# Attention, layer norm and routed experts on one core: residual added on TensorE, last tiles regrouped, transposes moved, more late buffers

## The chip, the cores and the metric

The kernel runs on one core of a Trainium2 chip. The metric is device time in microseconds, as a median over runs; the kernel before takes 759.22 us (three runs, 757.54 to 759.63). The five engines are TensorE (PE), VectorE (DVE), ScalarE (ACT), GpSimd (POOL) and SyncE (SP). Each runs its own list of instructions in order; they meet at semaphores only.

## What is computed

The input x is 4096 rows of 256 floats (batch 4 of 1024). Two stages, each followed by a layer norm:

```
q = x Wq + bq;  kv = (x Wdown + bdown) Wup + bup;  16 heads of 16
att[t,h,g] = softmax over g of q[t,h] . k[t,g] / 4     (heads attend to heads of one token)
x  = layernorm(x + (att v) Wout + bout)
p  = softmax(x Wg^T), 8 experts; keep the best two, renormalised
x  = layernorm(x + sum over the two experts of p * (((x W1a+b1a) * sigmoid(x W1b+b1b)) Wo + bo))
```

In the kernel before, rotary embedding is left out of q and k, since it multiplies both by the same rotation and cancels in q . k of one token. All floats are 32 bit at the interface; expert products are made of bfloat16 high and low halves.

## The kernel before

**Stage 1** (span 0 to about 447 us) takes 32 tiles of 128 tokens through a software pipeline of *slots* `j`, eight to a round `m`; `at = 8m + j` counts slots. `tile_of(m, j, lag)` says which tile a step treats in a slot: tile `at - lag - 2`. Each engine goes through its own slots in the order in which `slot` lists its steps:

- SP loads x (`xtok`, ring of four) and x transposed.
- PE (lines 463 to 532): scores (`ps_s`, L474, 16 fp32 matmuls with the identity that sum the products over the head dimension), transposes of the attention output (L484), latent (L493), q (L502), kv (L508), output projection into `ps_y` (L519, closed by a bias matmul L520); then, in a slot that closes a group of four tiles, the counting matmuls L528 to L531, which wait for `member` from DVE.
- ACT: layer norm statistics (L626 to L634), `gexp` (L639), copies out of PSUM, exp (L661), q and kv copies (L668, L675), `mean_shift` and x1 (L685, L688). At slot 36 it issues the loads of `b1` and `wo`.
- POOL: the products `sprod` of q and k (L806), reciprocal root `rstd` (L816), low halves of W1 (L820), and the sends: each tile is scattered to `routed_x` twice by an indirect DMA (L772), the first time with its first expert, and after a copy (L784) with its second. Tile t's first send is in slot t+11, its second in slot t+12; tiles 28 to 31 are sent in slot 39, four firsts and then four seconds.
- DVE: residual (`res`, L931), router logits (`lraw`, L935); in a slot with j = 2 or 6 the routing of the group that ended seven slots ago (31 steps counted in `route_step`, L940 to L1048); sums, reciprocals, maxima, products with v (L974) and their reduction (L1029).

After the last group DVE makes the tables of blocks (L1071 to L1092), ACT and SP pad the tails of the expert lists, and SP waits until all sends have landed.

**Block stage** (447 to 672 us): 71 blocks of 128 routed rows. SP loads a block (six buffers, each free when the result of six blocks ago has been scattered), ACT makes the high half (L716), POOL the low half (L849), PE transposes both (L555), ACT copies them out of `ps_xt` into `xts` (L710), PE multiplies by W1 of the expert in two halves of six matmuls, gate then linear (L569), DVE adds biases and multiplies (L1107 to L1114), ACT applies the sigmoid (L722), POOL scatters (L859). In PE's slot the four transposes of block b+1 come first; then a register load of the expert of block b (`pe.value_load`), then both halves of block b.

**Late stage** (672 us to the end): SP gathers both expert results of a tile (`yg`, eight buffers), POOL adds them (`mixed_g`, L871), PE transposes (L584) into one of two banks, ACT and DVE make high and low halves (L735, L1163, two buffers each), PE multiplies by Wo into one of two banks (L596), DVE adds x1 and makes statistics (L1133 to L1156), POOL the root (L877), ACT the output (L742) for a group of four, which it stores.

Of the kernel before, what the change touches and what calls it, by code (L numbers as in the profile page):

```python
# [26 lines left out]
P = 128  # L27
# [45 lines left out]
def postln_kernel(nc, d, out):  # L73

    with ExitStack() as ctx:
# [123 lines left out]
        mixed_g = w1_raw[:, 0:1024].rearrange("p (b n) -> p b n", b=2)  # L199
        gt_hi = w1_raw[:, 1024:1536].bitcast(BF16).rearrange("p (b n) -> p b n", b=2)  # L200
        gt_lo = w1_raw[:, 1536:2048].bitcast(BF16).rearrange("p (b n) -> p b n", b=2)
# [57 lines left out]
        y_ready, res_ready, ln_step = sem("y_ready"), sem("res_ready"), sem("ln_step")  # L259
# [31 lines left out]
        NORM, LN, ROUTE = 4, 4, 31  # L291
# [7 lines left out]
        gt_bank, wo_bank = [ps_q, ps_kv], [ps_s, ps_t]  # L299
# [35 lines left out]

        def group_of(m, j, steady):

            q = m * 2 + (j - 10) // GT
            return q, ((j - 10) // GT) % 2, j % GT == 2 and (steady or 0 <= q < NG), (lambda k: steady or q >= k)
# [32 lines left out]
        def _(sp):  # L372
# [69 lines left out]
        def _(pe):  # L442
# [20 lines left out]
            def slot(m, j, steady):  # L463
# [59 lines left out]
                q, k, live, past = group_of(m, j, steady)  # L523
                if live:
                    pe.wait_ge(route_step, ROUTE * q + 23)
                    for k in range(GT):
# [3 lines left out]
                    for k in range(GT):  # L530
                        mm = pe.matmul(ps_tot, ones_b[:], member[:, k], start=(k == 0), stop=(k == GT - 1))  # L531
# [10 lines left out]
            pe.wait_ge(gexp_ready, NG)  # L542

            def block_slot(m, j, steady):

                b, jb, live, past = block_of(m, j, 2, steady)
                if live:
                    pe.wait_ge(x_hi_done, b + 1)
                    pe.wait_ge(x_lo_done, b + 1)
                    if past(1):  # L550
                        pe.wait_ge(xt_copied, b)
                    for s in range(2):
                        for c in range(NC):
                            at = (s * NC + c) * BR
                            tr = pe.transpose(ps_xt[:, at:at + P], xsplit[:, jb, s, c * P:(c + 1) * P], eye_b[:])  # L555
                    tr.then_inc(xrow_t, 1)

                b, jb, live, past = block_of(m, j, 3, steady)
                if live:
# [4 lines left out]
                    for half in (1, 0):  # L564
                        n = 0
# [7 lines left out]
                        mm.then_inc(hidden_ready, 1)  # L573

            block_slots(pe, block_slot)

            def late_slot(m, j, steady):
                t, jt, live, past = late_tile(m, j, 2, steady)
                if live:
                    pe.wait_ge(mixed, t + 1)  # L580
                    if past(2):
                        pe.wait_ge(gt_lo_done, t - 1)
                    for c in range(CH):
                        tr = pe.transpose(gt_bank[jt % 2][:, c * P:(c + 1) * P], mixed_g[:, jt % 2, c * P:(c + 1) * P], eye[:])  # L584
                    tr.then_inc(gt_ready, 1)

                t, jt, live, past = late_tile(m, j, 4, steady)
                if live:
                    pe.wait_ge(gt_hi_done, t + 1)
                    pe.wait_ge(gt_lo_done, t + 1)  # L590
                    if past(2):
                        pe.wait_ge(res3_ready, t - 1)
                    n = 0
                    for gg, w in ((gt_hi, wo_hi), (gt_lo, wo_hi), (gt_hi, wo_lo)):
                        for c in range(CH):
                            mm = pe.matmul(wo_bank[jt % 2][:, 0:D], gg[:, jt % 2, c * P:(c + 1) * P], w[:, c],  # L596
# [9 lines left out]
        def _(act):  # L606
# [5 lines left out]
            def slot(m, j, steady):  # L612
# [23 lines left out]
                q, k, live, past = group_of(m, j, steady)  # L636
                if live:
                    act.wait_ge(route_step, ROUTE * q + 5)
                    act.activation(gexp[:], gdiff[:], ACT.Exp).then_inc(gexp_ready, 1)  # L639
# [38 lines left out]
                if live:  # L678
# [3 lines left out]
                    if past(U):  # L682
                        act.wait_ge(route_step, ROUTE * (m * 2 + (j - 6) // GT - 1))
# [66 lines left out]
        def _(pool):  # L750
# [24 lines left out]
            def send_first(t):  # L775

                pool.wait_ge(route_step, ROUTE * (t // GT + 1))
# [17 lines left out]
            def slot(m, j, steady):  # L795
# [14 lines left out]
                if live:  # L810
                    b = jt % 2
                    pool.wait_ge(ln_step, LN * (t + 1))
                    if past(U):
                        pool.wait_ge(x1_ready, t - U + 1)
                        pool.wait_ge(route_step, ROUTE * (m * 2 + (j - 6) // GT - 1))
# [10 lines left out]
                t = m * U + j - 11  # L826
                if 0 <= t < T - GT:
                    send_first(t)
                if 0 <= t - 1 < T - GT:
                    send_second(t - 1)  # L830
                if t == T - GT:
# [33 lines left out]
            def late_slot(m, j, steady):  # L865
                t, jt, live, past = late_tile(m, j, 1, steady)
                if live:
                    pool.wait_ge(gathered[jt], 16 * (m + (j - 1) // U + 1))
                    if past(2):
                        pool.wait_ge(gt_ready, t - 1)  # L870
                    pool.tensor_tensor(mixed_g[:, jt % 2], yg[:, jt, 0], yg[:, jt, 1], ALU.add).then_inc(mixed, 1)  # L871
# [10 lines left out]
        def _(dve):  # L882
# [23 lines left out]
            def slot(m, j, steady):  # L906
# [15 lines left out]
                q, k, routed, _ = group_of(m, j, steady)  # L922
                at = ROUTE * q
                of_group = slice(k * GT, (k + 1) * GT)

                if live4:
                    dve.wait_ge(y_ready, t4 + 1)
                    dve.wait_ge(x_in[jt4 % GT], 16 * rounds(m, j, 4))
                    if past4(2):
                        dve.wait_ge(x1_ready, t4 - 1)  # L930
                    dve.tensor_tensor(res[:, b4], ps_y[:, 0:D], xtok[:, jt4 % GT], ALU.add).then_inc(res_ready, 1)  # L931
                    dve.wait_ge(lx_copied, t4 + 1)
                    if past4(U):
                        dve.wait_ge(route_step, ROUTE * (m * 2 + (j - 6) // GT - 1))
                    dve.tensor_tensor(lraw[:, jt4], ps_y[:, D:D + E], lx[:, jt4], ALU.add).then_inc(lraw_ready, 1)  # L935
                if routed:

                    dve.wait_ge(x1_ready, GT * (q + 1))
                    dve.wait_ge(lraw_ready, GT * (q + 1))
                    dve.tensor_tensor(lscaled, lraw[:, of_group],  # L940
                                      rstd[:, of_group].rearrange("p (t o) -> p t o", o=1).broadcast_to([P, GT, E]),
                                      ALU.mult).then_inc(route_step, 1)
                    dve.tensor_tensor(lshift[:], wg_sum.rearrange("p (o e) -> p o e", o=1).broadcast_to([P, GT, E]),
                                      mean_shift[:, of_group].rearrange("p (t o) -> p t o", o=1).broadcast_to([P, GT, E]),
# [273 lines left out]
```

## Time and profile before

| | |
|---|---|
| median of three runs | 759.22 us |
| the profiled execution | 759.44 us |
| its span, first to last instruction | 757.6 us |
| busy: PE, DVE, POOL, ACT | 632.5, 602.8, 537.5, 295.7 us |
| granted TensorE clock, mean | 0.930 of 2.4 GHz |

Times in rows are microseconds from the start of the span. A row of a timeline gives start, duration, engine, line, operation, output and inputs, how many instructions in a row were merged, and in brackets how long the engine was idle before and what ended that. "issue" there means that the engine waited for nothing that the profile shows. Tensor names are those of the memory that a tile shares: `w_raw` stands for `xsplit`, `mixed_g` and the halves of it, `sprod` for `yg` and `b1`, `vprod` for `res3`, `grow` and the output, `xtok` for `xts`, `kv` for `xrow`, `ps_o` for `ps_xt`, `lraw` and other small things. A matmul of 32-bit floats shows as two records.

### The profile page before, as it was taken

The page shows a single profiled execution, that of the slowest core. Times are in us where ns is not written, and L with a number is a line of the kernel's source. Part 1 is how long each engine was busy: PE and PEld are TensorE (multiplying, and loading weights), DVE is VectorE, ACT ScalarE, POOL GpSimd, SP SyncE. Part 2 cuts the span into 40 slices and gives each one's busy share as a digit, 9 for nine tenths or more (in the row PEclk, how much of TensorE's full clock was granted, in tenths as well). Part 3 has the DMA queues.
Part 4 walks back from the last instruction along what each step waited for, and adds up shares of the span by engine and source line. Part 5 has one row for each costly group of instructions (what it writes and reads, how often), then busy time and mean ns, then how long its engine had stood idle before and what let it go on. Part 6 is the DMA issues. An engine that isn't in the chain of part 4 may idle for free.

```text
span 757.6 us, 12457 instructions
## 1 busy us (share of the span) xinstructions
PE 632.5 (83%) x3357; PEld 448.6 (59%) x3380; DVE 602.8 (80%) x1002; ACT 295.7 (39%) x746; POOL 537.5 (71%) x461
## 2 busy tenths in 40 slices
PE   5899979989799897999972209999999999948884
PEld 3688868868677686878751104444444444427773
DVE  1299999999999999999999406787778787736884
ACT  3015343434344343434322314544454454413544
POOL 3887959899898988989861635566566666637772
PEclk9899989999999999999995559999999999978998
DMA  7210201302213112121013532434434434349952
GB/s 216 63 55 29 69 29 35 113 28 72 83 43 98 42 49 98 50 91 43 28 43 148 217 102 77 140 123 129 133 127 141 133 127 145 121 182 388 320 195 84
DMA packets 48306, 83.57 MB, mean 110 GB/s; under 512 B 6606, under 2 KB 30926, under 8 KB 47215
## 3 DMA queue, kind: packets, MB, share of 16 engines
q1 hardware_dynamic: 33038, 45.71, 19.2%
q0 software_dynamic: 8816, 27.21, 10.2%
q10 hardware_dynamic: 6384, 9.84, 3.7%
q8 instruction: 31, 0.51, 0.3%
q14 instruction: 37, 0.30, 0.1%
HBM read 49.50 MB, written 33.24 MB: 109 GB/s over the span
## 4 chain that ended last, share of the span: by engine, by line
PE 53%; POOL 18%; issue 17%; DVE 7%; DMA 2%; ACT 2%; POOLq 0%; SPq 0%; DVEq 0%; ACTq 0%
PE ps_s L474 14%; POOL sprod L806 10%; POOL routed_x L772 5%; PE ps_kv L569 4%; PE ps_t L569 4%; PE ps_q L569 4%; PE ps_p L569 4%; PE ps_s L569 4%; PE ps_y L569 4%; PE ps_s L596 3%; PE ps_o L555 2%; POOL w_lo L820 2%; DVE ps_o L1029 2%; PE ps_q L502 1%; PE ps_t L596 1%
## 5 line engine op out<-in xcount | busy, mean ns | idle before, releaser
L474 PE MATMUL ps_s<-sprod,eye 128*128 128x256 f32 x1024 | 239.7, 394 | 16.3 <-POOL sprod L806 12.6
L806 POOL TENSOR_TENSOR sprod<-qt,kv 128x4096 f32<-128x4096 f32 x32 | 229.4, 7171 | 26.0 <-ACT qt L668 14.2
L474 PEld LDWEIGHTS ps_s<-sprod,eye 128*128 128x128 f32 x1024 | 200.5, 198 | 51.5 <-POOL sprod L806 15.6
L974 DVE TENSOR_TENSOR vprod<-ps_p,kv 128x4096 f32<-128x4096 f32 x32 | 141.3, 4416 | 0.0
L1029 DVE TENSOR_REDUCE ps_o<-vprod 128x256 f32<-128x4096 f32 x32 | 141.3, 4417 | 0.0
L849 POOL TENSOR_TENSOR w_raw<-kv,w_raw 128x256 bf16<-128x256 f32 x71 | 47.1, 663 | 68.4 <-ACT w_raw L716 68.4
L859 POOL DMA_INDIRECT routed_g<-vprod,row_id x71 | 71.3, 1005 | 26.3 <-issue 19.4
L772 POOL DMA_INDIRECT routed_x<-x,posi x64 | 64.3, 1005 | 33.6 <-POOL x L784 20.2
L871 POOL TENSOR_TENSOR w_raw<-sprod 128x512 f32<-128x512 f32 x32 | 40.7, 1272 | 22.4 <-PE ps_q L584 8.9
L626 ACT ACTIVATE junk<-res 128x256 f32<-128x256 f32 x32 | 13.3, 417 | 96.9 <-DVE res L931 96.9
L555 PE MATMUL ps_o<-eye_b,w_raw 128*128 128x128 bf16 x284 | 27.8, 221 | 19.3 <-POOL w_raw L849 18.0
L710 ACT COPY xtok<-ps_o 128x512 bf16<-128x512 bf16 x71 | 41.4, 583 | 6.1 <-PE ps_o L555 4.5
L555 PEld LDWEIGHTS ps_o<-eye_b,w_raw 128*128 128x128 bf16 x284 | 21.4, 99 | 37.2 <-issue 18.9
L661 ACT ACTIVATE ps_p<-sdiff 128x256 f32<-128x256 f32 x32 | 12.4, 388 | 70.6 <-DVE sdiff L1007 70.3
L519 PE MATMUL ps_y<-wout,ot 128*128 128x264 f32 x128 | 36.1, 405 | 4.2 <-ACT ot L647 4.2
L1107 DVE TENSOR_TENSOR ps_kv<-ps_kv,sprod 128x512 f32<-128x512 f32 x24 | 16.7, 695 | 27.0 <-PE ps_kv L569 25.7
L519 PEld LDWEIGHTS ps_y<-wout,ot 128*128 128x128 f32 x128 | 24.8, 197 | 21.4 <-issue 13.5
L716 ACT CAST w_raw<-kv 128x256 bf16<-128x256 f32 x71 | 29.2, 411 | 18.7 <-DMA kv<-routed_x 18.5
L820 POOL TENSOR_TENSOR w_lo<-w_raw,w_hi 128x512 bf16<-128x512 f32 x32 | 36.3, 1151 | 0.0
L502 PE MATMUL ps_q<-wq,xt 128*128 128x264 f32 x128 | 34.7, 395 | 0.0
L647 ACT COPY ot<-ps_t 128x256 f32<-128x256 f32 x32 | 11.9, 371 | 56.2 <-PE ps_t L493 36.8
L997 DVE TENSOR_REDUCE smax<-ps_s 128x16 f32<-128x256 f32 x32 | 12.0, 376 | 27.2 <-PE ps_s L474 27.2
(186 smaller groups left out, 1221.5 us busy)
## 6 DMA issues: line engine op xcount, KB each, us to landing
sprod<-routed_g SPq DMA_DIRECT2D x32, 512.0 KB, 6.3
kv<-routed_x SPq DMA_DIRECT2D x71, 129.0 KB, 2.2
w_raw<-in_w_dram SPq DMA_DIRECT2D x8, 1024.0 KB, 5.3
xtok<-in_x_dram SPq DMA_DIRECT2D x32, 128.0 KB, 2.1
sprod<-in_b_dram ACTq DMA_DIRECT2D x8, 512.0 KB, 7.5
out_dram<-vprod ACTq DMA_DIRECT2D x8, 512.0 KB, 3.6
xt<-in_xT_dram SPq DMA_DIRECT2D x31, 128.0 KB, 2.1
routed_x<-pad SPq DMA_DIRECT2D x11, 129.0 KB, 3.8
```

The lines of the kernel that those rows point to most:

```text
L474: mm = pe.matmul(ps_s[:, 0:HG], eye[:], sprod[:, b, k], start=(k == 0), stop=(k == DH - 1))
L502: pe.matmul(ps_q[:, 0:D + E], xt[:, jt % GT, c], wq[:, c], start=(c == 0), stop=False)
L519: pe.matmul(ps_y[:, 0:D + E], ot[:, c], wout[:, c], start=(c == 0), stop=False)
L555: tr = pe.transpose(ps_xt[:, at:at + P], xsplit[:, jb, s, c * P:(c + 1) * P], eye_b[:])
L569: mm = pe.matmul(hidden_bank[jb][half][:], xts[:, jb, x, kc], w[:, bass.ds(e, 1), at:at + HID].rearrange("p o n -> p (o n)"), start=(n == ...
L772: pool.indirect_dma_start(routed_x, bass.IndirectOffsetOnAxis(ap=posi[:, q % 2, n, s:s + 1], axis=0), x1[:, t], None).then_inc(sent[s][n], 16)
L806: pool.tensor_tensor(sprod[:, b].rearrange("p d (h g) -> p d h g", h=H), qr, kr, ALU.mult).then_inc(sprod_ready, 1)
L820: pool.tensor_tensor(w1_lo[:, bass.ds(g, 1), c * 512:(c + 1) * 512].rearrange("p o n -> p (o n)"), w1_raw[:, c * 512:(c + 1) * 512], w1_hi ...
L849: pool.tensor_tensor(xsplit[:, jb, 1], xrow[:, b % 6, 0:D], xsplit[:, jb, 0], ALU.subtract).then_inc(x_lo_done, 1)
L859: pool.indirect_dma_start(routed_g, bass.IndirectOffsetOnAxis(ap=row_id[:, b % 6:b % 6 + 1], axis=0), grow[:, b % 4], None).then_inc(g_out ...
L974: dve.tensor_tensor(vprod[:].rearrange("p (h d) g -> p h d g", h=H), ps_p[:, 0:HG].rearrange("p (h o g) -> p h o g", h=H, o=1).broadcast_t ...
L1029: dve.tensor_reduce(osum, vprod[:], AX.X, ALU.add).then_inc(norm_step, 1)
```

## The change

Four things are changed.

1. DVE's residual add is gone. PE adds x by a matmul of the identity with `xtok` between the projection and its bias; ACT's first statistics step reads `ps_y` and writes `res`, and waits for `y_ready` in place of DVE's add. DVE's logits step moves behind `zsum` and waits for that ACT step. SP refills `xtok` after `y_ready`.
2. Groups to route are 0-3, ..., 24-27, 28-30 and 31 (nine in place of eight), routed in slots 10, ..., 34, 37 and 38. Tiles 24 to 27 are sent in slot 35 and 28 to 31 in slot 38, each time four firsts, then four seconds.
3. In a block's slot PE's transposes of the next block stand between the gate half and the linear half.
4. In the late stage there are four buffers of `mixed_g`, `gt_hi` and `gt_lo` (two before), three banks for the transposes and three for the Wo products (two before), and waits that go with them.

```diff
+        GROUPS = [(t, GT) for t in range(0, T - GT, GT)] + [(T - GT, GT - 1), (T - 1, 1)]
-        gt_bank, wo_bank = [ps_q, ps_kv], [ps_s, ps_t]
+        gt_bank, wo_bank = [ps_q, ps_kv, ps_o], [ps_s, ps_t, ps_y]
...  group_of(m, j, steady)
+            last = m * U + j - 7
+            for q, (first, n) in enumerate(GROUPS):
+                if first + n - 1 == last:
+                    return q, first, n, True
...  SP
-                        sp.wait_ge(res_ready, t - GT + 1)
+                        sp.wait_ge(y_ready, t - GT + 1)
...  PE, slot
                         pe.wait_ge(lraw_ready, t)
+                        pe.wait_ge(ln_step, LN * (t - 1) + 1)
...
+                    pe.wait_ge(x_in[jt % GT], 16 * rounds(m, j, 3))
+                    pe.matmul(ps_y[:, 0:D], eye[:], xtok[:, jt % GT], start=False, stop=False)
                     mm = pe.matmul(ps_y[:, 0:D + E], ones_b[:], by_split[:], start=False, stop=True)
...  PE, block_slot (transposes() holds the four transposes and their waits, unchanged)
                     for half in (1, 0):
+                        if half == 0:
+                            transposes()
...  PE, late_slot
-                    if past(2):
-                        pe.wait_ge(gt_lo_done, t - 1)
+                    if past(3):
+                        pe.wait_ge(gt_lo_done, t - 2)
...
-                    if past(2):
-                        pe.wait_ge(res3_ready, t - 1)
+                    if past(3):
+                        pe.wait_ge(res3_ready, t - 2)
...  ACT, slot
-                    act.wait_ge(res_ready, t + 1)
+                    act.wait_ge(y_ready, t + 1)
...
+                    if past(2):
+                        act.wait_ge(x1_ready, t - 1)
-                    act.activation(junk[:], res[:, b], ACT.Copy, accum_out=xsum[:]).then_inc(ln_step, 1)
+                    act.activation(res[:, b], ps_y[:, 0:D], ACT.Copy, accum_out=xsum[:]).then_inc(ln_step, 1)
...  ACT, late_slot (DVE's gt_lo and POOL's mixed_g likewise: four buffers)
-                    if past(2):
-                        act.wait_ge(wo_ready, t - 1)
-                    act.copy(gt_hi[:, jt % 2], gt_bank[jt % 2][:]).then_inc(gt_hi_done, 1)
+                    if past(4):
+                        act.wait_ge(wo_ready, t - 3)
+                    act.copy(gt_hi[:, t % 4], gt_bank[t % 3][:]).then_inc(gt_hi_done, 1)
...  POOL, slot
+                if at - 11 in range(T - 2 * GT):
+                    send_first(at - 11)
+                if at - 12 in range(T - 2 * GT):
+                    send_second(at - 12)
+                if at == T + 3:
+                    for t in range(T - 2 * GT, T - GT):
+                        send_first(t)
+                    for t in range(T - 2 * GT, T - GT):
+                        send_second(t)
-                if t == T - GT:
+                if at == T + 6:
                     for t in range(T - GT, T):
                         send_first(t)
                     for t in range(T - GT, T):
                         send_second(t)
...  DVE, slot: the residual add is gone; behind zsum:
+                if live4:
+                    dve.wait_ge(y_ready, t4 + 1)
+                    dve.wait_ge(ln_step, LN * t4 + 1)
+                    dve.wait_ge(lx_copied, t4 + 1)
...
+                    dve.tensor_tensor(lraw[:, jt4], ps_y[:, D:D + E], lx[:, jt4], ALU.add).then_inc(lraw_ready, 1)
```

## Rows read from the trace of the kernel before

**Rows 1.** Windows: stretch, its length, busy us of each engine, clock, DMA share, GB/s.
```profile
124.00:379.00 255.00, 234.49 (x1141) 190.54 (x1141) 246.71 (x374) 100.34 (x305) 232.88 (x127) 0.98 0.20 63
447.00:672.00 225.00, 206.65 (x1113) 102.99 (x1136) 167.54 (x246) 103.71 (x214) 132.79 (x213) 0.98 0.39 125
```
**Rows 2.** Lines, POOL from 110 to 310 us, then its timeline, stage 1.
```profile
L806 POOL TENSOR_TENSOR sprod<-qt,kv 128x4096 f32<-128x4096 f32 x17 | 121.9, 7172 | 8.3 <-ACT qt L668 6.4 <-issue 1.6
...
207.36 7.17 POOL L806 TENSOR_TENSOR sprod<-qt,kv 128x4096 f32<-128x4096 f32 x1
...
255.81 7.17 POOL L806 TENSOR_TENSOR sprod<-qt,kv 128x4096 f32<-128x4096 f32 x1
```
**Rows 3.** Timeline, DVE, stage 1.
```profile
198.42 0.19 DVE L957 TENSOR_REDUCE gz<-gexp 128x4 f32<-128x32 f32 x1 [0.95 <-ACT gexp L639]
...
212.27 0.41 DVE L931 TENSOR_TENSOR res<-ps_y,xtok 128x256 f32<-128x256 f32 x1
212.60 0.17 DVE L935 TENSOR_TENSOR ps_o<-ps_y,lx 128x8 f32<-128x8 f32 x1
...
260.43 0.41 DVE L931 TENSOR_TENSOR res<-ps_y,xtok 128x256 f32<-128x256 f32 x1
```
**Rows 4.** Timeline, PE, two slots of stage 1 without a gap.
```profile
267.07 7.07 PE L474 MATMUL ps_s<-sprod,eye 128*128 128x256 f32 x32
...
277.51 7.07 PE L474 MATMUL ps_s<-sprod,eye 128*128 128x256 f32 x32
```
**Rows 5.** Timeline, end of stage 1: last product, x1, routing, sends.
```profile
379.02 7.17 POOL L806 TENSOR_TENSOR sprod<-qt,kv 128x4096 f32<-128x4096 f32 x1
...
387.06 0.60 ACT L688 ACTIVATE x<-res,mean_shift,rstd 128x256 f32<-128x256 f32 x1
...
389.52 0.19 DVE L940 TENSOR_TENSOR ps_o<-ps_o,rstd 128x32 f32<-128x32 f32 x1
...
404.55 0.17 DVE L1048 CAST posi<-ps_o 128x8 uint32<-128x8 f32 x1 [0.28 <-DVE ps_o L1041]
...
423.63 0.20 DVE L940 TENSOR_TENSOR ps_o<-ps_o,rstd 128x32 f32<-128x32 f32 x1 [3.30 <-ACT x L688]
...
429.85 0.17 DVE L1048 CAST posi<-ps_o 128x8 uint32<-128x8 f32 x1 [0.65 <-DVE ps_o L1041]
...
435.39 0.96 POOL L772 DMA_INDIRECT routed_x<-x,posi  x1 [0.30 <-issue]
...
443.43 0.97 POOL L772 DMA_INDIRECT routed_x<-x,posi  x1 [0.84 <-POOL x L784]
```
**Rows 6.** Timeline, block stage: transposes L555, products L569, the copy L710.
```profile
458.23 0.39 PE L555 MATMUL ps_o<-eye_b,w_raw 128*128 128x128 bf16 x4
...
461.04 0.39 PE L555 MATMUL ps_o<-eye_b,w_raw 128*128 128x128 bf16 x4
...
493.90 0.39 PE L555 MATMUL ps_o<-eye_b,w_raw 128*128 128x128 bf16 x4
...
494.75 0.58 ACT L710 COPY xtok<-ps_o 128x512 bf16<-128x512 bf16 x1
...
518.83 0.38 PE L555 MATMUL ps_o<-eye_b,w_raw 128*128 128x128 bf16 x4 [0.56 <-issue]
...
519.80 1.03 PE L569 MATMUL ps_kv<-w_hi,xtok 128*128 x4 [0.59 <-issue]
...
662.87 0.39 PE L555 MATMUL ps_o<-eye_b,w_raw 128*128 128x128 bf16 x4
```
**Rows 7.** Timeline, PE, late stage; then line 1156: durations least, median, most.
```profile
692.16 1.04 PE L596 MATMUL ps_s<-wo_hi,w_raw 128*128 128x256 bf16 x8
...
693.91 1.04 PE L596 MATMUL ps_t<-wo_hi,w_raw 128*128 128x256 bf16 x8
...
700.48 1.04 PE L596 MATMUL ps_s<-wo_hi,w_raw 128*128 128x256 bf16 x8
...
L1156 DVE SCALAR_TENSOR_TENSOR shift<-mv,rstd x8: 145/1027/1029, 698.2 to 751.0; 128x4 f32<-128x4 f32 x8
```

More of the change, by code:

```diff
@@ L288, in postln_kernel @@
         veps3_ready, rstd3_ready, out_ready = sem("veps3_ready"), sem("rstd3_ready"), sem("out_ready")
-        NORM, LN, ROUTE = 4, 4, 31
+        NORM, LN = 4, 4
+        GROUPS = [(t, GT) for t in range(0, T - GT, GT)] + [(T - GT, GT - 1), (T - 1, 1)]
+        ROUTED = [0]
+        for _, size in GROUPS:
+            ROUTED.append(ROUTED[-1] + 23 + 2 * size)
         SPLIT = 7
@@ L334, in rounds, with group_with @@
             return m * 2 + (j - lag - 2) // GT + 1
+        def group_with(t):
+            return max(q for q, (first, n) in enumerate(GROUPS) if first <= t)
         def group_of(m, j, steady):
-            q = m * 2 + (j - 10) // GT
-            return q, ((j - 10) // GT) % 2, j % GT == 2 and (steady or 0 <= q < NG), (lambda k: steady or q >= k)
+            last = m * U + j - 7
+            for q, (first, n) in enumerate(GROUPS):
+                if first + n - 1 == last:
+                    return q, first, n, True
+            return 0, 0, 0, False
         def g_out_done(eng, b):
@@ L529, in slot @@
                         pe.matmul(ps_pos[:, k], before_b[:], member[:, k], start=(k == 0), stop=True)
-                    for k in range(GT):
-                        mm = pe.matmul(ps_tot, ones_b[:], member[:, k], start=(k == 0), stop=(k == GT - 1))
+                    for k in range(size):
+                        mm = pe.matmul(ps_tot, ones_b[:], member[:, k], start=(k == 0), stop=(k == size - 1))
                     mm.then_inc(count_ready, 1)
@@ L541, in _, with transposes @@
             pe.wait_ge(table_step, TAB)
-            pe.wait_ge(gexp_ready, NG)
+            pe.wait_ge(gexp_ready, len(GROUPS))
             def block_slot(m, j, steady):
[L546 to L556, printed above, removed]
+                def transposes():
+                    b, jb, live, past = block_of(m, j, 2, steady)
+                    if live:
+                        pe.wait_ge(x_hi_done, b + 1)
+                        pe.wait_ge(x_lo_done, b + 1)
+                        if past(1):
+                            pe.wait_ge(xt_copied, b)
+                        for s in range(2):
+                            for c in range(NC):
+                                at = (s * NC + c) * BR
+                                tr = pe.transpose(ps_xt[:, at:at + P], xsplit[:, jb, s, c * P:(c + 1) * P], eye_b[:])
+                        tr.then_inc(xrow_t, 1)
                 b, jb, live, past = block_of(m, j, 3, steady)
@@ L573, in block_slot @@
                         mm.then_inc(hidden_ready, 1)
+                else:
+                    transposes()
             block_slots(pe, block_slot)
@@ L634, in slot @@
                     act.activation(veps[:, b:b + 1], sqsum[:], ACT.Identity, bias=eps[:], scale=1.0 / D).then_inc(ln_step, 1)
-                q, k, live, past = group_of(m, j, steady)
+                q, first, size, live = group_of(m, j, steady)
                 if live:
-                    act.wait_ge(route_step, ROUTE * q + 5)
-                    act.activation(gexp[:], gdiff[:], ACT.Exp).then_inc(gexp_ready, 1)
+                    act.wait_ge(route_step, ROUTED[q] + 5)
+                    act.activation(gexp[:, 0:size], gdiff[:, 0:size], ACT.Exp).then_inc(gexp_ready, 1)
                 t, jt, live, past = tile_of(m, j, 3, steady)
@@ L981, in slot @@
                     after_waits(dve)
-                    for n in range(GT):
-                        dve.max(top[:, n], score[:, n]).then_inc(route_step, 1)
+                    for i in range(n):
+                        dve.max(top[:, i], score[:, i]).then_inc(route_step, 1)
                 if live2:
@@ L987, in slot @@
                 if routed:
-                    dve.wait_ge(route_step, at + 12)
+                    dve.wait_ge(route_step, at + 8 + n)
                     after_waits(dve)
-                    for n in range(GT):
-                        dve.max_index(topi[:, n], top[:, n], score[:, n]).then_inc(route_step, 1)
+                    for i in range(n):
+                        dve.max_index(topi[:, i], top[:, i], score[:, i]).then_inc(route_step, 1)
                 if live1:
@@ L1059, in _ @@
             dve.wait_ge(w2_in, 16 * LATE_LOADS)
-            dve.wait_ge(route_step, ROUTE * NG)
+            dve.wait_ge(route_step, ROUTED[-1])
             step = 0
```

139 lines of the change are left out of this document (64 added, 75 removed).

## The prediction

> **What bounds the kernel now.** I read the busy time by stretch first, then in each stage the timeline of the engines that looked full, then what ended their idle time. In the long middle of stage 1 the windows show three engines near full: of 255 us PE is busy 234.5, DVE 246.7, POOL 232.9 [rows 1]. Busy time does not say which one sets the pace, so I take the period of four tiles on each. POOL goes from one product to the fourth next in 48.44 us [rows 2], DVE from one residual add to the fourth next in 48.16 [rows 3], and PE does a slot in 10.44 us when nothing stops it, 41.8 for four [rows 4]. So POOL sets the pace from about 124 us on, DVE has a quarter of a microsecond in hand, and PE over 5. Before that DVE sets it: POOL's idle time ahead of its products, 8.3 us in the stretch from 110 to 310, is nearly all one wait of 6.4 us for ACT, which waits for DVE's routing; later POOL waits for nobody [rows 2].
>
> At the end of stage 1 the chain is serial: last product at 379.02, x1 of tile 27, routing of its group, then of the last group (indices `posi` at 429.85), four first sends and four second sends on POOL until 444.40 [rows 5].
>
> In the block stage PE is busy 206.7 of 225 us [rows 1]. The reader is to look at the start of each set of transposes: the shortest distance is 2.81 us (458.23 to 461.04), but from 458.23 to 662.87 there are 68 distances, 3.01 on average [rows 6]. That is 0.20 x 68 = 13.5 us in which PE stood still. The pattern of the longer stalls is one of two pieces: the transposes come late, and then the products come 0.59 late once more, though their data (the copy of one block earlier) is long there [rows 6]. In program order only a register load stands there; it cannot run ahead while PE's sequencer is held up by the transposes' wait.
>
> In the late stage two tiles stand 1.75 us apart when nothing waits (692.16 to 693.91), but four take 8.32 (692.16 to 700.48), not 7.0 [rows 7].
>
> **The change, part by part.**
>
> *Residual on PE.* DVE loses one instruction that holds it 0.33 us start to start (212.27 to 212.60) [rows 3]. ACT's statistics no longer wait for DVE, so `gexp` is less often queued behind them; the wait of 0.95 us for it in a routing slot [rows 3] may fall to about 0.3 where ACT is ahead. PE gains one fp32 matmul of 256 columns: 7.07 us for 16 of them [rows 4] is 0.44 us. Its slot becomes 10.88, four 43.5, plus about 0.4 for counting (an estimate): still 4.5 us under POOL's 48.44. So:
> - Slots 6 to 10, where DVE sets the pace: 5 x 0.33 plus 0.6 for `gexp` = 2.2 us. Bounds: 1.6 without the `gexp` part, 0 if PE, now at 10.88 a slot, takes over as the bound there.
> - Steady part: 0, because POOL executes the same list. What DVE gains turns into idle time. The cover is POOL's 48.44; if that were not the bound, the saving would be at most 0.33 x 24 = 8 us.
> - Added waits: PE's wait for ACT's read of `ps_y` is for the tile before, a slot earlier; DVE's logits wait for the same read stands ahead of the products with v, and ACT does that read first in its slot. I price both at 0; from above by the 0.95 of the `gexp` wait in each of 8 groups, 8 us, if ACT were late every time.
>
> *Regrouping and sends.* The last product starts 2.2 earlier, at 376.8. Tile 27's x1 ends 8.6 after that start (387.66 less 379.02) [rows 5], 385.4. DVE, which in the trace begins to route 1.9 us after that x1 (389.52), has by then caught up with it, since its four slots are 1.3 us shorter than before and POOL's are not. Routing lasts 15.2 us with the tile's work in between (389.52 to 404.72) [rows 5]: indices at 400.7, with 0.1 for the moved logits step. Now POOL sends eight times in one go. A first send takes 0.96 + 0.30 = 1.26 us; four second ones take 8.05 (436.35 to 444.40) [rows 5]: together 13.1, to 414.0. Queued behind them on POOL is the root for tile 30, whose statistics are ready before; DVE's routing of 28 to 30 waits for it. Root and x1 take some 1.8 us (estimate), so routing starts at 415.8. Alone it took 6.4 us (423.63 to 430.02) [rows 5]; about 1 more for `gexp`, which now stands behind tile 31's statistics on ACT: 423.2. Tile 31 alone needs another 5.8 (6.4 less 0.6 for three fewer searches, an estimate): 429.0. The firsts of 28 to 30 (3.8 us) go meanwhile. Then one first and four seconds: 0.2 + 1.26 + 8.05, the last at 438.5, against 444.40. Stage 1 ends 6 us earlier. Ends: 2 (only the early slots) and 9 (also the second sends of 28 to 30 fall due earlier, and `gexp` free).
>
> *Transposes between the halves.* The number of instructions on PE is the same. The register load now comes after the linear half, which covers it with 1.29 us of matmuls, and a late wait for the transposes is followed by the linear half, which needs no load. So the second piece of a long stall (0.59) goes, and the first partly, since the load of a block's rows is wanted a gate half later relative to its predecessors. What is late next: the gate half of the next block needs ACT's copy of these transposes, with 1.29 + 0.22 = 1.51 us from their start rather than 2.81. The worst copy that I saw ends 1.43 after (493.90 to 495.33, ACT then being in the sigmoid [rows 6]); with the sigmoid now falling after the copy I expect about 1.1. I take an average of 2.87: 0.14 x 68 = 9.5 us. Bounds: 13.5 (no stall left) and a loss, for which see the rivals. The first block's products also need not wait for the second block's transposes: 0 to 2 us, I take 0.5. Block stage: 10 us.
>
> *Late buffers.* Loss per four tiles 8.32 - 7.0 = 1.3; six such cycles between the first tiles, where loads set the pace, and the end: 7.9 us. With the buffers of before, the transposes of tile t+2 waited for the low half of tile t, which stood behind DVE's `shift` step of 1.03 us, in 8.32 the largest piece. Now they wait for tile t-1's, and only the product waits: PE arrives 0.44 later (four fp32 transposes), so of about 1.0 some 0.4 remains per group. 6 x 0.9 = 5.5 us. Bounds 0 and 7.9.
>
> Line 1156 takes 0.145 us at least but 1.027 in the median [rows 7], for four elements a row. The Trainium skill, page "SBUF — State Buffer", section "Who interferes with whom", says that a DVE instruction with two SBUF inputs and a GpSimd one that reads SBUF shut each other out for a whole instruction. This one has two, and POOL's additions, with four buffers, will have less reason to stand still; by that rule the 1.03 stays and speaks against the full 7.9, without it 7.9 would be the term. I keep 0.4 of it per group.
>
> *Sum.* 6 + 10 + 5.5 = 21.5. The profiled execution took 759.44 for a span of 757.6, 1.8 around it; 759.4 - 21.5 = 737.9. It lies 0.2 above the median shown. Forecast 738.
>
> **Rivals.**
> - *The copy becomes PE's bound (slower).* Place: the gate half of every block, behind transposes, ACT's copy and the register load. It decides when transposes-to-products takes more than 1.51 us, and the whole kernel is slower from 1.51 + 0.20 + 11.5/68 = 1.88 on. For it: the 1.43 above leaves 0.08, and a load of 0.59 that starts only then would give 2.02 to 2.1. Against: most copies find ACT idle, and the load stands ahead of the wait, not behind. Price: 2.81 + 0.55 = 3.36 a block, 0.35 x 68 = 24 more than before, less 11.5: 772.
> - *Stalls of the block stage stay*, because they come from loads and POOL's low halves that are late, which the order on PE doesn't change; the 0.56 ahead of the transposes is of that kind. Then 759.4 - 11.5 = 748.
> - *The late stage stays*, bound by DVE's order (residual, statistics, `shift`, low half) rather than by buffers: 743.
> - *The regrouping returns nothing*: POOL's block of eight sends holds up tile 30 and the last group as much as the split gains; only the early 2.2 remain: 742. That the residual does not pay in the steady part is in the forecast already.
>
> **How the numbers follow.** Forecast, all three parts acting: 0.60, from 728 (9 + 14 + 7.9) to 744. Stalls stay: 0.14. Late stage stays: 0.08; regrouping: 0.06; both slower-than-forecast misses at once, about 753: 0.03. Slower: 0.09, 772. The range that leaves out the slower rival and the far ends: 728 to 753. What can be told from no change is about 0.3%, 2.3 us. Faster 0.89, same 0.03, slower 0.08 (a sliver of that rival lands within).
>
> **What the profile after would show.** POOL's four-tile period still 48.4; DVE idle in stage 1 instead of full; last send about 438, not 444.40; transposes-to-transposes 2.85 to 2.9 on average with few gaps of 0.5 behind them; four late tiles in 7.3 to 7.5. The prediction is wrong if PE waits for line 710's copy before most gate halves, if POOL's period moves, or if the gap from 435 to 444 only slides later.

## The result and the profile after

| | before | after |
|---|---|---|
| median | 758.71 us (4 runs, 757.54 to 759.63) | 733.51 us (4 runs, 732.68 to 735.14) |
| the profiled execution | 759.44 us | 735.14 us |
| its span | 757.6 us | 733.3 us |
| first load of a block issued | 446.91 | 439.64 |
| first products of a block | 454.23 | 444.96 |
| last products of a block | 667.89 | 647.98 |

The ratio is 0.967 (95% interval 0.965 to 0.969): 25 us less, against 21.5 forecast. (The median before is that of the three runs of 759.22 and one more.) The spans differ by 24.3 us, and the lower four rows cut these into 7.3 (stage 1), 2.0 (start of the block stage), 10.6 (its products) and 4.4 (late stage).

The windows of after (stretch, length, busy us and instructions of PE, PEld, DVE, ACT, POOL, clock, DMA share, GB/s) answer to [rows 1]. The middle of stage 1 is as full as before, with PE at 236.5 of 251. In the block stage the same 1113 matmuls now fill 201.8 of 210 us, where they were 206.7 of 225.

```profile
124.00:375.00 251.00, 236.52 (x1163) 192.41 (x1162) 241.84 (x353) 97.22 (x303) 229.28 (x126) 0.99 0.19 64
440.00:650.00 210.00, 201.83 (x1113) 99.97 (x1136) 162.82 (x246) 106.56 (x214) 125.54 (x212) 0.98 0.42 132
```

The timeline of after at the end of stage 1 answers to [rows 5]: last product, tile 27's x1, indices, sends, first load.

```profile
376.40 7.16 POOL L827 TENSOR_TENSOR sprod<-qt,kv 128x4096 f32<-128x4096 f32 x1
...
384.44 0.60 ACT L709 ACTIVATE x<-res,mean_shift,rstd 128x256 f32<-128x256 f32 x1
...
399.93 0.17 DVE L1072 CAST posi<-ps_o 128x8 uint32<-128x8 f32 x1 [0.28 <-DVE ps_o L1065]
...
400.94 0.96 POOL L793 DMA_INDIRECT routed_x<-x,posi  x1 [1.63 <-DVE posi L1072]
...
409.29 0.19 POOL L805 COPY x<-second 128x2 f32<-128x2 f32 x1 [1.57 <-DMA routed_x<-x,posi]
...
414.34 0.96 POOL L793 DMA_INDIRECT routed_x<-x,posi  x1 [0.84 <-POOL x L805]
...
416.89 0.19 DVE L957 TENSOR_TENSOR ps_o<-ps_o,rstd 128x24 f32<-128x24 f32 x1 [6.50 <-ACT x L709]
...
422.68 0.17 DVE L1072 CAST posi<-ps_o 128x6 uint32<-128x6 f32 x1 [0.22 <-DVE ps_o L1065]
...
427.15 0.16 DVE L1072 CAST posi<-ps_o 128x2 uint32<-128x2 f32 x1 [0.17 <-DVE ps_o L1065]
...
436.17 0.96 POOL L793 DMA_INDIRECT routed_x<-x,posi  x1 [0.84 <-POOL x L805]
...
439.64 4.81 SPq L435 DMA_DIRECT2D kv<-routed_x  x5
```

The reader is to see that DVE stands still for 6.50 us ahead of 416.89, because tile 30's x1 waits for its root behind POOL's eight sends, as forecast (415.8). The wait of 1.57 was not: tile 25's second send waits until its first has landed, while the 4 MB of `b1` load.

The timelines of PE in the block stage, first before, then after, with the first and last products (compare [rows 6]):

```profile
454.23 1.49 PE L569 MATMUL ps_kv<-w_hi,xtok 128*128 x3 [0.81 <-ACT xtok L710]
...
667.89 0.59 PE L569 MATMUL ps_s<-w_lo,xtok 128*128 x2
```
```profile
444.96 1.49 PE L586 MATMUL ps_kv<-w_hi,xtok 128*128 x3 [1.17 <-ACT xtok L731]
...
451.14 0.39 PE L570 MATMUL ps_o<-eye_b,w_raw 128*128 128x128 bf16 x4
...
644.30 0.38 PE L570 MATMUL ps_o<-eye_b,w_raw 128*128 128x128 bf16 x4 [0.51 <-issue]
644.52 1.03 PE L586 MATMUL ps_q<-w_hi,xtok 128*128 x3
...
647.98 0.59 PE L586 MATMUL ps_s<-w_lo,xtok 128*128 x2
```

From 451.14 to 644.30 there are 68 distances, 2.84 on average (3.01 before, forecast 2.87). The last stall of this kind, 0.51, shows the change of pattern: products follow the late transposes at 0.22, with no second gap. Summed over all starts, PE stood still for at most 3.1 us ahead of transposes and 13.0 behind them before; now it is 2.4 and 2.9. (These are distances of starts less the shortest, 0.22 from transposes to products, a slow first block included; a missing record counts as 0.22 too.)

PE's late stage, after, answers to [rows 7]; the last row gives `shift`: least, median and most in ns.

```profile
688.30 0.60 PE L615 MATMUL ps_s<-wo_hi,xtok 128*128 128x256 bf16 x4 [0.63 <-issue]
...
696.09 0.60 PE L615 MATMUL ps_t<-wo_hi,xtok 128*128 128x256 bf16 x4 [0.64 <-issue]
...
L1180 DVE SCALAR_TENSOR_TENSOR shift<-mv,rstd x8: 144/694/1279, 678.6 to 726.7; 128x4 f32<-128x4 f32 x8
```

Four tiles take 7.79 us where one group stalls; 8.32 before, 7.0 without a stall. The 7.3 to 7.5 that the prediction expected is seen in no steady group: four groups have a stall of 0.8, the others none.

### The profile page after: what moved, and what is told of

It is laid out like the page before. It is cut to its first block, busy times and chain, and to the rows that moved or that the text cites. A ratio compares the mean times of both kernels' runs of the same rounds, so it can differ in the third digit from the quotient of the medians.

```text
span 733.3 us, 12569 instructions
## 1 busy us (share of the span) xinstructions
PE 636.2 (87%) x3418; PEld 455.6 (62%) x3441; DVE 594.1 (81%) x994; ACT 295.6 (40%) x747; POOL 530.1 (72%) x461
## 4 chain that ended last, share of the span: by engine, by line
PE 33%; issue 23%; DVE 19%; POOL 18%; DMA 3%; ACT 1%; POOLq 0%; SPq 0%; DVEq 0%; ACTq 0%
DVE ps_o L1053 11%; POOL sprod L827 9%; PE ps_kv L586 4%; PE ps_q L586 4%; PE ps_s L586 4%; PE ps_t L586 4%; PE ps_p L586 4%; PE ps_y L586 4%; PE ps_s L485 3%; POOL w_raw L897 3%; POOL w_lo L841 2%; PE ps_o L570 2%; POOL routed_x L793 2%; DMA routed_x<-x,posi 1%; DMA sprod<-routed_g 1%
## 5 line engine op out<-in xcount | busy, mean ns | idle before, releaser
L485 PE MATMUL ps_s<-sprod,eye 128*128 128x256 f32 x1024 | 233.2, 387 | 18.3 <-POOL sprod L827 16.1
L485 PEld LDWEIGHTS ps_s<-sprod,eye 128*128 128x128 f32 x1024 | 195.7, 193 | 52.1 <-POOL sprod L827 19.7
L731 ACT COPY xtok<-ps_o 128x512 bf16<-128x512 bf16 x71 | 41.6, 586 | 82.2 <-PE ps_o L570 82.2
L519 PE MATMUL ps_kv<-wup,lat 65*128 65x512 f32 x64 | 33.7, 607 | 0.0
```

The lines of the kernel that those rows point to most:

```text
L485: mm = pe.matmul(ps_s[:, 0:HG], eye[:], sprod[:, b, k], start=(k == 0), stop=(k == DH - 1))
```

## Experiments

Each kernel is the kernel after with one edit, unless it says otherwise; times are medians of four runs beside the kernel before on the same chip (757.3 to 757.9 there). Kernels whose stage 1 is that of after issued their first block load between 438.98 and 441.38, so a difference of 2 us there is near what single executions scatter. Beside the kernel after, the kernel before took 758.71, about 1 us more than here, so a difference of 1 us to 733.5 is not told apart either.

### Transposes back ahead of both halves

```diff
+                transposes()
                 if live:
                     e = pe.value_load(...)
...
-                        if half == 0:
-                            transposes()
...
```

> The kernel after, with the transposes of the next block put back ahead of both halves, the register load behind them; all else as after (733.5). My theory: the 11.4 us that the block stage lost come from this order alone. The 68 distances go back to 3.0 us on average and the time to about 745 (744 to 746). Rival: the stage became shorter for another reason (the clock, or what the end of stage 1 leaves behind); then 734 and distances of 2.84.

Measured: 747.09 us (ratio 0.986, 0.984 to 0.988), 13.6 over after. First to last products 214.7 us (448.16 to 662.87) against 203.0, distances 3.02. The theory holds for the distances, and the time is slightly above its range. The profiled execution, the slowest of the four (749.72), also began its blocks 1.7 later than after and lost 1.5 before the first products. Timeline of PE:

```profile
507.46 0.38 PE L570 MATMUL ps_o<-eye_b,w_raw 128*128 128x128 bf16 x4 [0.26 <-issue]
508.39 1.03 PE L585 MATMUL ps_t<-w_hi,xtok 128*128 x4 [0.54 <-issue]
...
662.87 0.59 PE L585 MATMUL ps_s<-w_lo,xtok 128*128 x2
```

The stall in two pieces is back.

### The same, with the register load first

```diff
                 if live:
                     e = pe.value_load(...)
+                transposes()
+                if live:
                     pe.wait_ge(xt_copied, b + 1)
...  and no transposes between the halves, as in the run above
```

> As the run before this one, transposes ahead of both halves, but with the register load of block b's expert ahead of them, so that only the waits for data stand between the transposes and the products. My theory: nearly all of the stall is the load, which PE's sequencer can begin only when the transposes' wait is over; in the kernel before, 3 us of idle time stand ahead of the transposes and 13 behind them. The 13 go, the distances average 2.83 to 2.87, the time is 734 to 737. Rival: what counts is where the transposes stand to ACT's copy and to the halves, the load is cheap: stalls behind the transposes stay, distances 3.0, time 744 to 746.

Measured: 736.96 us (ratio 0.972, 0.970 to 0.975). The two kernels hold the same instructions on PE; only the load has passed the transposes, and 10.1 us are gone. First to last products 204.1 us, distances 2.86, 0.8 us of stall behind transposes in all (12.0 in the kernel above). Timeline of PE, the longest late set of transposes in the steady part:

```profile
602.62 0.38 PE L570 MATMUL ps_o<-eye_b,w_raw 128*128 128x128 bf16 x4 [0.64 <-issue]
602.86 1.03 PE L586 MATMUL ps_kv<-w_hi,xtok 128*128 x4
```

The transposes are 0.64 late and the products follow at once. So the stall was the load, not where the transposes stand; standing between the halves is worth about 1 us more in the products, and about 1 before the first ones.

### Groups of four and the old sends

```diff
-        GROUPS = [(t, GT) for t in range(0, T - GT, GT)] + [(T - GT, GT - 1), (T - 1, 1)]
+        GROUPS = [(t, GT) for t in range(0, T, GT)]
```
with the sends of the kernel before (one first and one second send a slot).

> The kernel after with eight groups of four again, and the sends tile by tile as before (firsts a slot ahead of the seconds, tiles 28 to 31 in slot 39). My theory: the last send ends at 441 to 442, which is the 444.4 of the kernel before less the 2.6 by which the last product is earlier; against 437.1 that is 4 to 5 us, time about 738. Rival: regrouping returns nothing, the 7.3 us of stage 1 come from the residual alone: last send at 437, time 733 to 734.

Measured: 735.75 us (ratio 0.971, 0.969 to 0.973), 2.2 over after; the last send ends at 439.12. Between both expectations: of the 7.3 us of stage 1 the residual on PE alone brings 5.3 (2.7 of them by the last product, which starts at 376.29), regrouping 2.0, which is near the scatter. Timeline of POOL: tile 31's root and the last send.

```profile
416.86 0.57 POOL L837 TENSOR_TENSOR rstd<-veps,mhalf 128x1 f32<-128x1 f32 x1 [4.06 <-ACT veps L655]
...
438.16 0.96 POOL L793 DMA_INDIRECT routed_x<-x,posi  x1 [0.84 <-POOL x L805]
```

### The residual back on DVE

```diff
-                    pe.matmul(ps_y[:, 0:D], eye[:], xtok[:, jt % GT], start=False, stop=False)
...  ACT
-                    act.wait_ge(y_ready, t + 1)
+                    act.wait_ge(res_ready, t + 1)
...  DVE, first in its slot
+                    dve.tensor_tensor(res[:, b4], ps_y[:, 0:D], xtok[:, jt4 % GT], ALU.add).then_inc(res_ready, 1)
...  the logits step behind it, as in the kernel before
```

> The kernel after with the residual back on DVE (the add ahead of the logits step, statistics behind it), PE's extra matmul gone; groups, sends and the rest as after. Undoing the regrouping cost only 2 of the 7.3 us of stage 1, so my theory now: the residual on PE carries the rest, 2.6 by the last product (376.4 back to 379.0) and 2 to 3 in the drain, where ACT's copy of `ot` for the next tile stands behind statistics that wait for DVE's add (idle before that matmul 1.64 us against 0.46, twice). Time 738 to 739. Rival, my sum on record: the residual gives only the early slots, 2.2; then 736.

Measured: 744.23 us (ratio 0.982, 0.980 to 0.984), 10.7 over after, well above both expectations. The last product starts at 378.83, 2.4 later, as expected; the last send ends at 448.07, 10.9 later. Timelines of ACT (first row) and POOL:

```profile
405.07 0.42 ACT L642 ACTIVATE junk<-res 128x256 f32<-128x256 f32 x1 [5.74 <-DVE res L953]
...
406.86 0.57 POOL L832 TENSOR_TENSOR rstd<-veps,mhalf 128x1 f32<-128x1 f32 x1 [11.98 <-ACT veps L650]
...
409.75 0.97 POOL L788 DMA_INDIRECT routed_x<-x,posi  x1 [0.30 <-issue]
...
418.02 0.19 POOL L800 COPY x<-second 128x2 f32<-128x2 f32 x1 [3.50 <-DMA routed_x<-x,posi]
...
447.10 0.97 POOL L788 DMA_INDIRECT routed_x<-x,posi  x1 [0.84 <-POOL x L800]
```

DVE gets to tile 29's add only after its long reduction, ACT's statistics wait for that (5.74), POOL's root for the statistics (11.98), and the eight sends stand behind that root. They start at 409.75 instead of 400.94 and run into the loads of `b1`: the first send issued at 409.75 had landed only by 418.02. This kernel's stage 1 is also the one of before with the regrouping alone. The end of the last send for all four:

| | old groups and sends | new groups and sends |
|---|---|---|
| residual on DVE | 444.40 | 448.07 |
| residual on PE | 439.12 | 437.13 |

By these traces, one of each kernel, regrouping loses 3.7 us by itself and gains 2.0 beside the other edit. Where stage 1 is that of after, the last send ends between 436.46 and 438.89, so the 3.7 is not far above the scatter and the 2.0 is within it.

### Two buffers and two banks in the late stage

```diff
-        gt_bank, wo_bank = [ps_q, ps_kv, ps_o], [ps_s, ps_t, ps_y]
+        gt_bank, wo_bank = [ps_q, ps_kv], [ps_s, ps_t]
...  and % 2 and the waits of the kernel before in place of % 4, % 3
```

> The kernel after with the late stage as before: two buffers of the sum and of its halves, two banks each. My theory: the 5.7 us of the late stage are this part's, so 739 (738 to 740), four tiles again 8.3 us apart. Rival: the stage is bound by DVE's order and by loads, and became shorter for another reason: 734, four tiles 7.5.

Measured: 739.48 us (ratio 0.976, 0.973 to 0.979), 6.0 over after; four tiles 8.31 apart again. As expected. Timeline of PE:

```profile
686.59 0.63 PE L603 MATMUL ps_q<-eye,w_raw 128*128 128x128 f32 x4 [0.87 <-DVE kv L1187]
687.05 0.60 PE L615 MATMUL ps_s<-wo_hi,xtok 128*128 128x256 bf16 x4
...
695.36 0.60 PE L615 MATMUL ps_s<-wo_hi,xtok 128*128 128x256 bf16 x4
```

### The low half ahead of `shift`

```diff
 ...  DVE, late_slot
+                    dve.tensor_tensor(gt_lo[:, t % 4], gt_bank[t % 3][:], gt_hi[:, t % 4], ALU.subtract).then_inc(gt_lo_done, 1)
                 g, k, live, past = late_group(m, j, 8, steady)
...
                     dve.scalar_tensor_tensor(out=shift3[:, k], ...).then_inc(shift3_ready, 1)
-                    dve.tensor_tensor(gt_lo[:, t % 4], ...
```

> The kernel after with DVE's low half (`gt_lo`) ahead of `shift` in a late slot. My theory: what is left of the late stall is 0.6 to 0.8 us a group of four (7.78 less 7.0), the low half that stands behind a `shift` of 1.0 to 1.28 us. Five groups: 3 us less, 730 to 732, four tiles 7.0 us apart. Rival: the long step now delays the next add or ACT's output as much, and PE stands just the same: 733 to 734.

Measured: 734.42 us (ratio 0.970, 0.969 to 0.972), no gain: the rival. Now ACT starts its four outputs of a group (2.08 us) that much later, the high halves stand behind them, and PE waits for those instead. Four tiles take 7.75 to 7.81 in four groups. Timeline of PE, then `shift`:

```profile
696.54 0.60 PE L615 MATMUL ps_s<-wo_hi,xtok 128*128 128x256 bf16 x4 [0.61 <-ACT xtok L756]
...
L1186 DVE SCALAR_TENSOR_TENSOR shift<-mv,rstd x8: 147/746/842, 676.3 to 724.6; 128x4 f32<-128x4 f32 x8
```

### One operand of `shift` in PSUM

```diff
-        mv3 = sb("mv3", [P, 2, GT, 2])
+        mv3 = ps_p[:, 0:2 * GT * 2].rearrange("p (k t v) -> p k t v", k=2, t=GT)
```

> The kernel after with `mv3` in PSUM, so that `shift` reads one operand from SBUF in place of two; order as after. Theory of the shared port (two SBUF inputs are shut out while POOL reads): `shift` takes 0.15 to 0.3 us in every group, four tiles 7.0 to 7.2 apart, 730 to 732. Rival: the step is long because of something else (its wait for POOL's root, or any overlap with POOL's additions): `shift` stays at 1.0 to 1.3, 733 to 734.

Measured: 730.14 us (ratio 0.964, 0.963 to 0.966), 3.4 under after, and 4.3 under the run above, which was timed on the same chip. All eight `shift` steps take 0.144 to 0.163 us, PE has no gap after the start of the stage, and the late stage lasts 82.2 us from the last products (85.3 after).

```profile
L1180 DVE SCALAR_TENSOR_TENSOR shift<-ps_p,rstd x8: 144/145/163, 676.3 to 721.3; 128x4 f32<-128x4 f32 x8
```

Same order and same neighbours on POOL: the operand's place alone makes the difference. This is what the Trainium skill, page "SBUF — State Buffer", section "Who interferes with whom", says: a DVE instruction with at most one SBUF input, outside the 2-port performance modes, does not contend with GpSimd.

### Two late buffers, and the operand in PSUM

The edits of the two-buffer kernel and of the last one together.

> Two late buffers and two banks as in the kernel before (739.5 in that form), with `mv3` in PSUM. It tells whether the late stall is the long `shift` alone, which the buffers only cushion, or also the ring of two. Theory of the port: with `shift` at 0.15 us the low half of tile t is early enough for two buffers, four tiles 7.0 to 7.2 apart, 730 to 732. Rival: two buffers stall for themselves (transposes of tile t+2 wait for the low half of tile t whatever `shift` takes): four tiles 7.6 or more, 735 to 738.

Measured: 738.38 us (ratio 0.975, 0.973 to 0.977), only 1.1 under two buffers alone, with an interval that overlaps; four tiles 8.3 apart though `shift` takes 0.14. Timelines of ACT, DVE, DVE and PE, then `shift`:

```profile
694.55 2.08 ACT L763 ACTIVATE vprod<-vprod,shift,rstd 128x256 f32<-128x256 f32 x4
...
696.76 0.42 DVE L1157 TENSOR_TENSOR vprod<-ps_s,x 128x256 f32<-128x256 f32 x1 [1.27 <-ACT vprod L763]
...
697.75 0.69 DVE L1187 TENSOR_TENSOR kv<-ps_q,xtok 128x512 bf16<-128x512 f32 x1
...
698.59 0.63 PE L603 MATMUL ps_q<-eye,w_raw 128*128 128x128 f32 x4 [0.94 <-DVE kv L1187]
...
L1180 DVE SCALAR_TENSOR_TENSOR shift<-ps_p,rstd x8: 143/144/163, 676.4 to 729.0; 128x4 f32<-128x4 f32 x8
```

With a ring of two PE waits for the low half, which waits for the high half and the next residual, and both wait for ACT's four outputs. The rival holds: there were two causes. With a ring of two, either gives a stall of about 0.9 ahead of these transposes (0.87 with the long `shift`, 0.94 with the short one), so removing `shift` alone gains next to nothing. With four buffers only `shift` was left to stall, 0.8 a group, and with it gone nothing.

### Roots ahead of the sends

```diff
-                act.dma_start(b1 ...) and wo in slot 36
+                sp.dma_start(b1 ...) and wo, behind SP's slots
...  POOL
+                if at == T + 4:
                     for t in range(T - 2 * GT, T - GT):
                         send_second(t)
...              the last two lines of slot 38, behind both sends of 28 to 30
+                    send_first(T - 1)
+                    send_second(T - 1)
```

> The kernel after with another end of stage 1: SP in place of ACT issues the loads of `b1` and `wo` (5.4 us on ACT's queue, ahead of tile 30's statistics), the four second sends of tiles 24 to 27 stand a slot later, behind the root of tile 30, and tile 31 is sent after both sends of 28 to 30. My theory: the chain is tile 30's x1, held by POOL's eight sends. Routing of 28 to 30 then starts at 408 to 411 in place of 416.9, that of 31 at 418, the last send ends at 429 to 432: 727 to 729. Rival: POOL is simply full of sends, and each one moved pushes another: 732 to 734.

Measured: 734.59 us (ratio 0.969, 0.967 to 0.971), no gain; last send at 438.63. But not for the rival's reason. Timelines of DVE (two rows) and POOL:

```profile
413.35 0.19 DVE L958 TENSOR_TENSOR ps_o<-ps_o,rstd 128x24 f32<-128x24 f32 x1 [1.93 <-ACT x L707]
...
417.60 0.18 DVE L975 TENSOR_REDUCE gz<-gexp 128x3 f32<-128x24 f32 x1 [3.32 <-ACT gexp L658]
...
436.63 0.19 POOL L803 COPY x<-second 128x2 f32<-128x2 f32 x1 [3.03 <-DMA routed_x<-x,posi]
```

Routing of 28 to 30 does start 3.5 earlier, and then waits 3.32 for `gexp`, which on ACT stands behind tile 31's statistics; and tile 31's second send waits 3.03 for the first to land, with nothing between them.

### The fastest: both findings together

```diff
...  ACT, slot 37 (T + 5): exp_of_group() ahead of the statistics
+                if m * U + j == T + 5:
+                    exp_of_group()
...  POOL, slot 38
+                    for t in range(T - GT, T - 1):
+                        send_first(t)
+                    send_second(T - GT)
+                    send_first(T - 1)
+                    for t in range(T - GT + 1, T):
+                        send_second(t)
...  with the loads on SP, the seconds of 24 to 27 in slot 36, and mv3 in PSUM
```

> The kernel after with `mv3` in PSUM (3.4 us less when alone) and an end of stage 1 in which the chain found in the last try is cut: loads of `b1` and `wo` on SP, second sends of 24 to 27 behind tile 30's root, and now `gexp` of group 28 to 30 ahead of tile 31's statistics (the wait of 3.32 us for it had eaten the gain), and tile 31's first send a place later than the second of tile 28, with three seconds behind it to cover its landing (3.03 us when it was last but one). My theory: indices of 28 to 30 at 418 to 419, of 31 at 423 to 424, last send ends at 431 to 433 in place of 437.1; with the mean in PSUM 724 to 727. Rival: the next thing in line on POOL or DVE takes it back, last send at 436 or later: 730.

Measured: 725.89 us (724.99 to 726.54; ratio 0.959, 0.956 to 0.961), 7.6 under after and 31 under before. Last send 432.40, first load 434.98, late stage 80.7 us. Timelines of DVE and POOL:

```profile
418.54 0.17 DVE L1080 CAST posi<-ps_o 128x6 uint32<-128x6 f32 x1 [0.21 <-DVE ps_o L1073]
...
431.44 0.96 POOL L798 DMA_INDIRECT routed_x<-x,posi  x1 [0.84 <-POOL x L810]
```

## Why the prediction was right, point by point

**Total.** 733.5 lies inside the range of 728 to 753, near the forecast of 738. Stage 1, the block stage and the late stage each became shorter, as forecast; how much of stage 1 the regrouping gave is not settled.

**Residual, steady part (0).** Right. POOL's products come 48.37 us apart for four (204.93 to 253.30) against 48.44, so the same list sets the pace. The added matmul takes 0.43 us from start to start (272.46 to 272.89), as priced. PE, busy 236.5 of 251, has 2.8 us in hand in four tiles (4.5 in the prediction). That DVE would stand idle instead of full was wrong: it is busy 96% of the stretch, 97% before. Part of what it saved went to one step of four elements, below.

**Residual, early slots (2.2).** Right. The last product starts at 376.40; forecast 376.8. Nearly all of the gain arises in one early stretch: the product that starts at 97.07 before is 0.15 earlier after, the one at 123.85 is 2.35 earlier.

**Regrouping and sends (last send 438.5).** The times were right within 2 us: indices of 24 to 27 at 400.10 (400.7), eight sends to 415.30 (414.0, without the wait of 1.57 for a landing), routing of 28 to 30 at 416.89 (415.8), indices of 31 at 427.31 (429.0), last send 437.13. The chain, tile 30's root behind eight sends, is the one forecast. The attribution to the two edits failed, and that 6 came near the 7.3 measured is in this part luck. Of the 6 us for stage 1 I gave 2.2 to the residual and the rest to regrouping, and the rival "the regrouping returns nothing" stood at 742, with "only the early 2.2" left. The runs give 5.3 to the residual and 2.0 to regrouping on top, and the kernel with the old groups takes 735.75. The term missed is the drain: there DVE's add stood behind a reduction of 4.4 us, and ACT's statistics and its copy for the next tile behind the add ("idle before" ahead of PE's projection 0.46 now, 1.64 before, twice). It gives 2.6 us of the 5.3, the early slots the rest. I looked at the add's 0.33 us and not at who waits for it once POOL no longer sets the pace. The first of those two projections, before, then after:

```profile
407.45 2.13 PE L519 MATMUL ps_y<-wout,ot 128*128 128x264 f32 x4 [1.64 <-ACT ot L647]
```
```profile
401.66 2.13 PE L531 MATMUL ps_y<-wout,ot 128*128 128x264 f32 x4 [0.46 <-ACT ot L668]
```

**Transposes between the halves (10).** Right, and low: 10.6 in the products and 2.0 before the first ones (I took 0.5). The theory, a register load that cannot run while PE's sequencer is held up by the transposes' wait, is shown by the load-first kernel: it gets 10.1 us from moving that load alone. I read only the long gaps of 0.59 as the load; nearly all of the 13 us behind transposes were, also the gaps of 0.2 to 0.4 behind transposes that were not late for the engine.

**Copy as PE's bound (slower).** Not seen. PE waits for the copy once, before the first products (1.17 us); the distances stay at 2.81 to 2.82 but for four stalls of 0.20 to 0.67. ACT now waits for PE's transposes 71 times, 82 us in all.

**Late buffers (5.5; its 6 x 0.9 is 5.4).** 4.4 by the traces, 6.0 by the run with two buffers; right in size, in part by luck. The residue of 0.4 a group that I left for `shift` is 0.8 where it occurs (7.79 less 7.0) but occurs in fewer groups. The mechanism was half of it: I put the stall down to the low half behind `shift` alone. With two buffers ACT's four outputs do the same, as the run with `shift` at 0.14 shows.

**The weighed rule.** The step stays long beside POOL's additions: 0.69 in the median, up to 1.28, about one addition (1.27). In the kernel before, too, each of its six long executions ends within 0.03 us of the addition that it began beside, as here at 707.59 and 707.57:

```profile
706.30 1.27 POOL L871 TENSOR_TENSOR w_raw<-sprod 128x512 f32<-128x512 f32 x1 [0.24 <-PE ps_kv L584]
706.56 1.03 DVE L1156 SCALAR_TENSOR_TENSOR shift<-mv,rstd 128x4 f32<-128x4 f32 x1
```

The traces agree with the rule that the prediction weighed (the Trainium skill, page "SBUF — State Buffer", section "Who interferes with whom"). The measured gain of taking one operand out of SBUF is 3.4 us.

**What stays open.** The last 2.0 us of the regrouping are near the scatter of single executions and were not repeated. Why the stage starts differ by up to 2.4 us between executions of the same instructions was not looked into.

## What to carry to other kernels

A register load behind a wait in an engine's list cost up to 0.75 us here each time that the wait was late; put it ahead of the wait, or behind work that covers it. Price an instruction by who waits for it in each stage, not by its length: the residual add was worth nothing in the steady part, 2.4 to 2.7 us in the early slots, and in the drain 2.6 with the old groups and 8.5 with the new ones. What an edit is worth depends on what stands beside it: the regrouping seems to lose 3.7 us alone and no longer does so with the residual on PE. When a stall moves from one instruction to the next as you reorder, look for what makes the instruction long.

## What the runs showed of the hardware that was not expected

- The register load on TensorE's queue: up to 0.75 us behind one late wait, 12 to 13 us over 71 blocks, and 0.8 when it stands first.
- A DVE step on four elements a row takes 0.145 us, or up to 1.28 beside a POOL instruction, with two SBUF operands. In stage 1 a step with one SBUF operand did it too: `vsum_eps` rose from 200 to 822 ns on average. The first two rows give line, count, busy us and mean ns, for eight tiles from 207.36 before and from 205 after; the last two are one of its steps after, and POOL's product beside it:

```profile
L1014 DVE TENSOR_SCALAR vsum_eps<-vsum 128x4 f32<-128x4 f32 x2 | 0.4, 200 | 0.0
```
```profile
L1038 DVE TENSOR_SCALAR vsum_eps<-vsum 128x4 f32<-128x4 f32 x2 | 1.6, 822 | 0.0
...
242.32 7.16 POOL L827 TENSOR_TENSOR sprod<-qt,kv 128x4096 f32<-128x4096 f32 x1
...
248.70 0.82 DVE L1038 TENSOR_SCALAR vsum_eps<-vsum 128x4 f32<-128x4 f32 x1
```

  In the trace of after, four of these steps began beside a product of POOL; they took 0.41 to 0.83 us, and each ended within 0.05 us of the product. In the kernel before, and with the residual back on DVE, none began beside a product, and they took 0.15 to 0.44. The Trainium skill, page "SBUF — State Buffer", section "Who interferes with whom", lists this operation among those that can take the shared ports; no run changed its operand.
- Where POOL awaited the landing of an indirect send, it took 8.3 us from its start (409.75 to 418.02, residual on DVE) while the 4 MB of `b1` came in, and 4.0 (432.64 to 436.63, roots ahead of the sends) without them.
